# A 16-head cross attention: block transfers of one 4 KB run per partition, and the last pair's transfers on ScalarE's queue

**Profile.** The page is one execution under the profiler, slowest core; times in us unless marked ns, Lnnn a source line. Parts: engine busy times, 40 slices in busy tenths (PEclk is TensorE's granted clock), DMA queues, the critical chain, the costliest instruction groups (busy, mean ns, idle before and its releaser), DMA issues.

```text
span 1734.7 us, 23139 instructions
## 1 busy us (share of the span) xinstructions
PE 1536.3 (89%) x7045; PEld 629.1 (36%) x7050; DVE 1248.7 (72%) x2802; ACT 867.8 (50%) x1893; POOL 335.5 (19%) x593
## 2 busy tenths in 40 slices
PE   7889999999995999999999784447987999999998
PEld 3333333333331332233443222224433455544443
DVE  7677878787785688885737899996667677743423
ACT  3655555555452276675436663331353565663333
POOL 1000100001020322114771000000001122124443
PEclk9999999999997999999999996777998899989999
DMA  2167657667679521400000000000103333000000
GB/s 112 35 147 158 150 132 157 153 143 158 138 170 181 143 97 35 119 2 1 1 0 0 1 1 1 1 1 10 64 1 84 78 81 81 3 1 0 1 1 25
DMA packets 71111, 115.61 MB, mean 67 GB/s; under 512 B 14128, under 2 KB 31552, under 8 KB 70220
## 3 DMA queue, kind: packets, MB, share of 16 engines
q1 hardware_dynamic: 70508, 113.73, 27.7%
q10 hardware_dynamic: 480, 0.39, 0.1%
HBM read 32.74 MB, written 9.44 MB: 24 GB/s over the span
## 4 chain that ended last, share of the span: by engine, by line
PE 66%; DVE 19%; ACT 5%; issue 4%; SPq 4%; DMA 1%; POOL 0%; POOLq 0%; DVEq 0%; ACTq 0%
PE ps L647 6%; PE ps L1269 6%; PE ps L1151 6%; PE ps L666 5%; PE ps L1313 5%; PE ps L1769 4%; PE ps L1770 3%; PE ps L1684 3%; PE ps L1668 3%; PE ps L1777 3%; SPq L973 3%; DVE arena L2134 2%; DVE stat L828 2%; PE ps L636 2%; DVE arena L2121 2%
## 5 line engine op out<-in xcount | busy, mean ns | idle before, releaser
L1444 DVE TENSOR_REDUCE stat<-ps 128x1 f32<-128x512 f32 (+3 forms) x512 | 279.0, 581 | 85.5 <-PE ps L1155 43.3
L1375 ACT ACTIVATE arena<-ps 128x512 f32<-128x512 f32 (+3 forms) x512 | 241.9, 518 | 140.2 <-PE ps L1317 68.2
L764 ACT ACTIVATE arena<-ps,stat 128x544 f32<-128x544 f32 x256 | 182.6, 715 | 193.4 <-DVE stat L828 192.8
L828 DVE TENSOR_REDUCE stat<-ps 128x1 f32<-128x544 f32 x256 | 173.2, 718 | 93.2 <-PE ps L647 92.4
L666 PE MATMUL ps<-arena 128*64 128x512 f32 (+1 forms) x640 | 169.1, 623 | 19.0 <-DMA arena<-wE_sb 19.0
L1151 PE MATMUL ps<-arena 72*128 72x128 bf16 (+1 forms) x480 | 166.2, 355 | 5.8 <-DVE stat L1444 5.3
L1313 PE MATMUL ps<-arena 75*128 75x512 bf16 (+1 forms) x480 | 162.5, 347 | 3.5 <-ACT arena L1375 2.6
L647 PE MATMUL ps<-arena 64*128 64x272 f32 x1024 | 153.0, 417 | 10.4 <-ACT arena L764 8.1
L1800 DVE TENSOR_TENSOR arena<-arena,ps 128x512 f32<-128x512 f32 (+1 forms) x76 | 52.1, 687 | 116.7 <-ACT arena L1789 116.6
L647 PEld LDWEIGHTS ps<-arena 64*128 64x128 f32 x1024 | 88.8, 187 | 106.1 <-ACT arena L764 88.4
L2019 ACT ACTIVATE reg<-arena,reg 128x16 f32<-128x16 f32 x254 | 66.2, 315 | 105.4 <-DVE arena L2134 102.1
(11 more groups left out here) (395 smaller groups left out, 2692.9 us busy)
## 6 DMA issues: line engine op xcount, KB each, us to landing
arena<-reg SPq DMA_DIRECT2D x256, 128.0 KB, 2.4
arena<-arena SPq DMA_DIRECT2D x256, 128.0 KB, 2.4
arena<-b_parts SPq DMA_DIRECT2D x180, 96.0 KB
b_parts<-arena SPq DMA_DIRECT2D x64, 128.0 KB, 1.8
arena<-wE_sb SPq DMA_DIRECT2D x128, 32.0 KB, 1.9
reg<-wM_dram SPq DMA_DIRECT2D x1, 3072.0 KB, 10.4
reg<-wB_dram SPq DMA_DIRECT2D x1, 2048.0 KB, 11.5
reg<-wM_dram SPq DMA_DIRECT2D x1, 2048.0 KB, 9.2
```

Of the source, the lines that this page charges most:

```text
L764: e.activation(prob_of(P, r).rearrange("p (a k) -> p a k", a=2), score_banks(2 * P + r), ACT.Exp, bias=x_neg[:, at_:at_ + 1], accum_out=x_ ...
L828: e.tensor_reduce(x_neg[:, n % 4:n % 4 + 1], score_banks(n), AX.XY, ALU.max, negate=True).then_inc(sem("max_done"), 1)
L1375: e.activation(p_t[:, m % 8, q0:T], ps[:, S2_BANKS[m % S2], q0:T], ACT.Exp).then_inc(exp_done, 1)
L1444: e.tensor_reduce(nm[:, G % 2, u // 4, u % 4:u % 4 + 1], ps[:, step % S1, 0:keys(u)], AX.X, ALU.max, negate=True).then_inc(max_done, 1)
```

**Timings so far.**

- time, median of 3 runs: 1732.21 us (1727.12 to 1737.75)
- the profiled execution: its own time, its span: 1736.56 us, 1734.7 us
- TensorE busy: 1536.3 us (89%)
- VectorE busy: 1248.7 us (72%)
- ScalarE busy: 867.8 us (50%)
- GpSimd busy: 335.5 us (19%)
- block transfers (L973): 2 x 256, 128 KB each, median 2.4 us from issue to landing
- context transfers (L978): 128, 32 KB each, median 1.9 us from issue to landing

**Computes.**

```python
def _L0_xattn_ref(image_embeds, latents, ...):       # image_embeds: context, latents: x
    x = layer_norm(image_embeds, ln1_g, ln1_b)
    l = layer_norm(latents, ln2_g, ln2_b)
    q = l @ Wq                                       # 16 heads of 64
    kv = jnp.concatenate([x, l], axis=1) @ Wkv       # 32 + 512 = 544 keys
    k, v = jnp.split(kv, 2, axis=-1)
    ...                                              # to heads
    w = jnp.einsum('bhqd,bhkd->bhqk', q * scale, k * scale)
    w = jax.nn.softmax(w.astype(jnp.float32), axis=-1)
    out = jnp.einsum('bhqk,bhkd->bhqd', w, v)
    return out.transpose(0, 2, 1, 3).reshape(B, S_lat, INNER) @ Wo
```

**Change tried.** The order of the dimensions in `x_pt`, `x_ptc` and `raw` becomes such that what one transfer moves for one partition is one run of 4 KB (1 KB for the context) instead of two of 2 KB (512 B); the turning transpose reads its blocks in another order and the value matmuls read with another stride. The issuing code becomes a function `spread`; the sync queue calls it for pairs 0 to 30, and ScalarE calls it for pair 31 at step 128. The score steps of the next block are spread otherwise over the last steps (`HEAD`). XP is 32, XPAIRS is 128.

```diff
@@ -454,8 +454,8 @@
             Wq, Wkv, Wo = wt["Wq"], wt["Wkv"], wt["Wo"]
             XP, XPAIRS, XHALF = B * 8, B * 32, KEYS // 2
             c = Carve()
-            x_pt = c(4 * 4 * T).rearrange("p (s r b k q) -> p s r b k q", s=2, r=2, b=4, k=4)
-            x_ptc = c(2 * T).rearrange("p (r b q) -> p r b q", r=2, b=4)
+            x_pt = c(4 * 4 * T).rearrange("p (s b r k q) -> p s b r k q", s=2, r=2, b=4, k=4)
+            x_ptc = c(2 * T).rearrange("p (b r q) -> p b r q", r=2, b=4)
             prob_at = c.at
             x_prob = c(6 * KEYS).rearrange("p (s k) -> p s k", s=3)
             x_qq = c(2 * T).rearrange("p (a t) -> p a t", a=2)
@@ -524,8 +524,8 @@
                 return v_at(i) and ("v",) + v_at(i) or early_at(i) or chain_at(i)
 
             head_steps = 32
-            HEAD = {XPAIRS: (0, 4), XPAIRS + 1: (4, 8), XPAIRS + 2: (8, 12), XPAIRS + 3: (12, 16), XPAIRS + 4: (16, 20),
-                    XPAIRS + 5: (20, 23), XPAIRS + 6: (23, 26), XPAIRS + 7: (26, 29), XPAIRS + 8: (29, 32)}
+            HEAD = {XPAIRS: (0, 8), XPAIRS + 1: (8, 12), XPAIRS + 2: (12, 15), XPAIRS + 3: (15, 18), XPAIRS + 4: (18, 20),
+                    XPAIRS + 5: (20, 24), XPAIRS + 6: (24, 27), XPAIRS + 7: (27, 30), XPAIRS + 8: (30, 32)}
             HEAD_QK = {XPAIRS + 5: 0, XPAIRS + 6: 1}
             XSTEPS = XPAIRS + 12
 
@@ -662,7 +662,7 @@
                         for j in range(2):
                             h = 2 * hp + j
                             v_of = x_vv[:, b % 2, k, :] if k < 4 else x_vc[0:S, b, :]
-                            p_of = x_pt[:, g % 2, j, :, k, :] if k < 4 else x_ptc[0:S, j, :, :]
+                            p_of = x_pt[:, g % 2, :, j, k, :] if k < 4 else x_ptc[0:S, :, j, :]
                             i = e.matmul(ps[64 * j:64 * j + 64, 6, :].rearrange("p (b q) -> p b q", b=4),
                                          v_of[:, h * 64:h * 64 + 64], p_of, start=(k == 4), stop=(k == 3),
                                          skip_group_check=True)
@@ -798,6 +798,8 @@
                     r, n = i % 4, i // 4 + 1
                     if i and inv_at(i - 1) is not None:
                         inv_read(inv_at(i - 1))
+                    if i == XPAIRS:
+                        spread(e, XP - 1)
                     if i >= XPAIRS:
                         continue
                     if r == 3 and late(i) and n < XP:
@@ -835,8 +837,8 @@
                         e.wait_ge(*landed_by(n - 2))
                     at_ = prob_at + 2 * KEYS * (P % 3)
                     heads = arena[:, at_:at_ + 2 * (T + 2 * S)].rearrange("p (r k) -> p r k", r=2)[:, :, 0:T]
-                    e.transpose(raw[n % 2].rearrange("p (r k q c) -> p r k q c", r=2, k=16, q=4)[:, :, :, q, :],
-                                heads.rearrange("p r (k c) -> p r k c", c=S))
+                    e.transpose(raw[n % 2].rearrange("p (a k q c) -> p a k q c", a=8, k=4, q=4)[:, :, :, q, :],
+                                heads.rearrange("p r (g k) -> p g r k", g=4))
                     e.transpose(raw_ctx[:, n % 2, :, q, :],
                                 x_prob[:, P % 3, T:T + 2 * S].rearrange("p (r c) -> p r c", r=2)).then_inc(sem("turned"), 1)
 
@@ -961,23 +963,26 @@
                     wide(e, g)
             early_parts = {"wide": lambda e: wide(e, XP - 1)}
 
+            def spread(e, n):
+                e.wait_ge(sem("turned"), 4 * n + 4)
+                if n >= 2:
+                    e.wait_ge(sem("pv_done"), n - 1)
+                src = raw[n % 2].rearrange("p (g k) -> p g k", g=4)
+                dst = x_pt[:, n % 2].rearrange("p b r k q -> p b (r k q)")
+                for g in range(4):
+                    for b in range(4):
+                        e.dma_start(dst[32 * g:32 * g + 32, b, :],
+                                    src[32 * b:32 * b + 32, g, :]).then_inc(landed[n % 2], 16)
+                if n:
+                    e.wait_ge(sem("ctx_used"), n)
+                for b in range(4):
+                    e.dma_start(x_ptc[0:S, b].rearrange("p r q -> p (r q)"),
+                                raw_ctx[32 * b:32 * b + 32, n % 2].rearrange(
+                                    "p r q c -> p (r q c)")).then_inc(landed[n % 2], 16)
+
             def b2_sp(e):
-                for n in range(XP):
-                    e.wait_ge(sem("turned"), 4 * n + 4)
-                    if n >= 2:
-                        e.wait_ge(sem("pv_done"), n - 1)
-                    src = raw[n % 2].rearrange("p (r g k) -> p r g k", r=2, g=4)
-                    dst = x_pt[:, n % 2].rearrange("p r b k q -> p r b (k q)")
-                    for g in range(4):
-                        for b in range(4):
-                            e.dma_start(dst[32 * g:32 * g + 32, :, b, :],
-                                        src[32 * b:32 * b + 32, :, g, :]).then_inc(landed[n % 2], 16)
-                    if n:
-                        e.wait_ge(sem("ctx_used"), n)
-                    for b in range(4):
-                        e.dma_start(x_ptc[0:S, :, b, :],
-                                    raw_ctx[32 * b:32 * b + 32, n % 2].rearrange(
-                                        "p r q c -> p r (q c)")).then_inc(landed[n % 2], 16)
+                for n in range(XP - 1):
+                    spread(e, n)
                     if n == XP - 4:
                         early_parts["sp_out"](e, 0)
                     if n == XP - 3:
```

**Estimate beforehand.** TensorE was taken to bound the cross attention loop, and late sync queue issue the end of the stage. Gains of 1, 8, 2 to 3 and 2 us made 13 to 14 us, hence 1718 us, range 1708 to 1729.

**Effect.** Change in run time: +0.49%.

| | before | after |
|---|---|---|
| time, median of 14 runs each | 1732.03 us (1727.12 to 1741.48) | 1742.57 us (1732.19 to 1747.32) |
| ratio after to before | | 1.0049 (1.0031 to 1.0067) |
| the profiled execution: its time, its span | 1736.56 us, 1734.7 us | 1735.71 us, 1733.6 us |

The kernel became slower by 0.5%, about 8.5 us by the ratio; the two medians differ by 10.5 us. The two profiled executions do not show this in their spans: the one of before lies above its median, the one of after near the lowest of its 14. The place where the time went is read from the marks of the stage itself.

A forecast was written before the change was run, and what follows sets the result against it.

The forecast's parts named there:

- The second queue: End of the cross attention stage: sending pair 31 from idle ScalarE frees nothing pair 30 waits for; no gain or loss counted.
- The issue was to get cheaper: End of the stage, sync queue: halved runs cut issue to some 0.43 us a piece, 4 us per pair, twice: 8 us.
- The landing was taken to be bound by issue: End of the stage: pair 30's value matmuls wait on late sync queue issue, so cheaper issue ends that wait sooner; within the 8 us.
- Four more score steps ahead of the wait: End of the stage: moving score steps that had to follow into TensorE's idle hole saves 2 to 3 us.
- A shorter idle stretch: End of the stage: less TensorE idling gives back part of the low-clock time, 2 us.
- The 1.08 us that the prediction set beside them: End of the stage: pair 30's first four value matmuls take 1.97 us, the same four 1.08 once the clock is back.
- the 1 us put down for it: Cross attention loop: TensorE sets the pace, so cheaper transfers bring little, perhaps 1 us.
- The named way to a slower kernel: Loop: reordered read makes the 1.23 us transpose half as long again, VectorE sets the pace, 1770 us; slower by over 1%: 0.05.

**Why the prediction was wrong.**

The forecast was 1718 us, 14 us faster, with a range from 1708 to 1729; the kernel took 1742.57 us, and 1732.03 before. That the change stayed within 1%, to which the prediction gave 0.63, is luck as far as the sum goes: the gains did not come, and a loss that it had at nothing took their place.

**The main cause.** The last pair's transfers (pair 31), moved to ScalarE's queue, are issued at the same time as those of the pair before it (pair 30) on the sync queue. The transfer engines were already full there (DMA share 1.07 before the change, 1.04 after it), so the new 2 MB went in between the bytes that TensorE was waiting for. The first value matmul of pair 30 moved from 29.71 to 37.26 us behind the first packing transfer, and TensorE's wait for the landing grew from 15.13 to 20.17 us although four more score steps were placed in front of it. Moving only those transfers to ScalarE's queue made the kernel before 0.8% slower (1741.52 us); taking only that out of the changed kernel gave the time of before (1731.41 us, ratio 1.0003). Delaying ScalarE's transfers until pair 30 had landed gave 1729.03 us (ratio 0.9995): the overlap in time is the cost.

**The second queue was put at nothing.** The prediction said that sending pair 31 from ScalarE "frees nothing that pair 30 waits for". True, and here the reasoning stopped too early. It asked what the second queue frees and not what it takes. The sign of the forecast was lost here. As an estimate, 7.55 us at the 206 GB/s of that stretch are 1.6 MB, three quarters of pair 31's 2.1 MB. With the old layout and only the queue changed, the engines moved 192 and 184 GB/s from 545 to 558 and from 558 to 567 us, against 192 and 185 with one queue. Pair 30's blocks took a median of 10.6 us to land in the changed kernel instead of 7.8, and pair 31's 11.1 instead of 6.0.

In the Trainium skill, the page DMA: Bandwidth & Descriptors says under "Rules for kernel authors" that spreading transfers over several issuing engines does not add bandwidth, since they run on the same 16 engines and interleave, and saves issue time only. Its section "Queues, rings and completion order" says that each engine takes the queues in turn, a packet at a time. The traces agree on the rate and on the interleaving, by the rates and landings just named; that the turns go by packets no run here shows.

**The issue was to get cheaper: 4 us for the 20 pieces of a pair, twice, 8 us.** This term came to nothing. It took the price of packing transfers with 24 runs of 4 KB (0.41 us each) for that of block transfers with 32 such runs. Halving the runs left the issue at 0.63 us a piece (16 in 10.03 us with nothing else issuing) against 0.64; with ScalarE's queue issuing beside it, it was 0.68 in the changed kernel. The context pieces, with a quarter of the bytes, cost the same: 0.63 us before (four in 2.51 us) and 0.62 after (2.49 us). So neither the number of runs nor the bytes set the issue time of these transfers; what does was not tested.

**The landing was taken to be bound by issue.** Even cheaper issue need not have brought those 8 us. In the trace of before, the issue of pair 30's last context piece ended at about 551.6, and the value matmuls could start only at 558.57, 7 us later, where the median from issue to landing is 1.9 us. That gap was on the rows that the prediction read. It meant a backlog on the transfer engines: pair 30's blocks took 7.8 us to land there against 2.4 in the loop, and the window over the idle stretch has the share at 1.07.

**Four more score steps ahead of the wait: 2 to 3 us.** The idle time did fall, from 15.13 to 12.28 us, when the last pair stayed on the sync queue. But from the landing to the end of the stage only 0.56 us was saved (32.92 to 32.36), and the whole kernel did not move measurably.

**A shorter idle stretch was to give back part of the low-clock time: 2 us.** The idle stretch became longer, and the granted clock of the 52 us around it fell from 0.74 to 0.67. The four matmuls behind the wait took 1.97 us as before. The 1.08 us that the prediction set beside them is of four matmuls of another shape (128 rows, not 32); the four of the same shape took 1.07 us at 574.80 in the trace of before, so this reading changes nothing.

**What held.** The loop did not change: TensorE was busy 227.96 of 238 us against 228.51, and the 1 us put down for it does not show. The named way to a slower kernel, a dearer transpose, did not happen (1235 ns against 1234).

**What to carry to other kernels.**

Before a transfer is moved to a second queue, read the DMA share of the stretch. In this kernel the engines were full there (1.07); the second queue added no rate and delayed what the first had in flight by 7.55 us. The transfer that is needed later should then be issued behind the one that is needed first. Landing times well above their median in the loop (7.8 us against 2.4) were the sign of the backlog, and neither issue slots nor an idle issuing engine were what was short. Fewer and longer runs are to be priced by a row of the same shape of transfer, not by one that resembles it in run length only.

**What the runs showed of the hardware.**

The issue time of a block transfer on the sync queue did not follow its runs: 0.64 us with 64 runs of 2 KB and 0.63 us with 32 runs of 4 KB. On ScalarE's queue it was 0.64 us (16 in 10.29) when ScalarE issued after pair 30 had landed. With the sync queue issuing beside it, it was 0.70 us in the changed kernel (11.24 by 16) and 0.66 us with runs of half the length (10.58 by 16). In the loop, the landing stayed at a median of 2.4 us through the change of runs, while the packets of the whole kernel fell from 71,111 to 50,629.

With full transfer engines and runs of 2 KB the rate was 192 and 185 GB/s (545 to 558 and 558 to 567 us) with one queue issuing, in the kernel before, and 192 and 184 with pair 31 moved to a second queue and nothing else changed. In the changed kernel, with runs of 4 KB and two queues, it was 206 GB/s from 545 to 558 us.

A difference of 7.6 us at 600 us of the span is not seen in the spans of two single executions. The addition that ends the stage stood 7.56 us later after the change, yet the profiled span was 1.1 us shorter. In later stages, which the change does not touch, the granted clock of the two executions differed too (0.84 before and 0.91 after between 1300 and 1400 us, 0.93 and 1.00 between 1500 and 1600); that this made up for the 7.56 us is likely but was not worked out.
